# Text columns weighted inside the scores, text sums dropped, GpSimd work cut in thirds: a change to an early-fusion attention kernel

## The chip, the core and the metric

The kernel runs on one core of a Trainium2 chip. The metric is device time in microseconds (us) of one execution. Five engines work beside each other and meet at semaphores: TensorE (PE; its weight loads are listed as PEld), VectorE (DVE), ScalarE (ACT), GpSimd (POOL) and SyncE (SP), which issues most DMAs. TensorE's clock has two levels, 1.2 and 2.4 GHz; the profile shows the granted share as 0.50 and 1.00.

## The reference

For each of 8 batches an image gives 784 tokens of width 64 and a text gives 77. The image tokens stand three times in the sequence (`tokens = concat([q, k, tokens])`, all equal), the text tokens once. The sequence of 3*784 + 77 tokens then goes through one attention block and one feed-forward block:

```
scores = einsum("bhid,bhjd->bhij", q, k) * D ** (-0.5)
attn   = softmax(scores, axis=-1)
out    = einsum("bhij,bhid->bhjd", attn, v) * gate
```

The weighted sum runs over i, the rows of the softmax. The feed-forward block picks about half of the tokens by a routing weight (top-k, ties by order), passes them through a GELU network, and adds the result to the tokens.

## The kernel before

Equal tokens are computed once: the kernel works on NU = 861 unique tokens (784 + 77), and gives an image token its weight of three in the softmax's denominator and in the values. The unique tokens are cut into T = 7 tiles of P = 123 (112 image, 11 text), so columns of the text stand in each tile's last 11 places.

The batches run as a software pipeline in eight bodies: "first" (body 0), a loop of six "steady" bodies (1 to 6), and "last" (body 7), with a prologue before and an epilogue behind. A body has 14 steps, s0 to s13: two groups of four heads times seven tiles of rows. A step does, for each of four heads: TensorE's score product into one of three PSUM slots (`scores`, L1602: 512 and 350 columns), VectorE's negated row maximum (`maximum`, L1097), ScalarE's exponential with a running row sum (`exp_scores`, L892), which frees the slot. After the fourth score of step s TensorE multiplies the exponentials of step s-1 with the scaled values (`attend`, L1620) into `o_acc`. After most scores it also issues three bf16 products of zeros into spare columns of `o_acc` (`keep_busy`, L1609).

The scaled values need the softmax's denominator. With image columns counted three times it is (up to a factor of two) 1.5 times the row sum less the sum over text columns: VectorE sums the text columns of the step before (`text_sums`, L1108) and combines (`denominators`, L1114) behind the first maximum of a step, and takes the reciprocal (L1119) and scales the values (`scale_values`, L1124) behind the second.

Between the heads stand the jobs of the neighbouring batches, at hand-written places (step, head); a job takes a slot in the same rotation of three. Those that matter here:

- q and k of a group are evicted from PSUM by ScalarE (`evict_query_key`, L868, at (0,2), (1,0), (9,0), (9,2)), rounded to a high part, and GpSimd computes the low part (`low_part`, L364). SP then copies high and low parts into the layout that the scores read.
- GpSimd computes the argument of GELU (`gelu_arg`, L668 to L672), around s5 and s6, while VectorE compares routing weights (`compare`, L1164).
- The routing's threshold: GpSimd finds it (`find_edge`, L678), and at (12,3) VectorE marks tokens above and at the threshold (`tied_tokens`, L1180, L1181) and sums the marks of the latter (L1183). At (13,0) TensorE counts ties with that sum (job C6, `count_ties`, L1675) and VectorE picks the tokens (`selection`). At (13,1) TensorE embeds the patches of a later batch (job A3, `embed`, 28 small fp32 products, L1499).
- At (1,0) and (8,2) VectorE multiplies `o_acc` with the gate (`gate_output`, L1130).

Each engine runs its instructions in order, so a wait holds all that stands behind it.

```python
            def scores(body, b, s, h):
...
                for a, z in pieces(NU + 1):
                    ins = pe.matmul(j.tile[0:P, a:z], qs[g][:, h, t * P:(t + 1) * P], ks[g][:, h, a:z],
                                    start=True, stop=True)
                j.fill(ins)
```

## Time and profile before

| | |
|---|---|
| median of 3 runs | 1127.18 us (1125.48 to 1132.68) |
| the profiled execution | 1127.88 us, of which the span from first to last instruction is 1126.4 |
| mean granted TensorE clock | 0.869 |
| TensorE busy | 941.6 us (84%) |
| VectorE busy | 829.2 us (74%) |
| ScalarE busy | 688.8 us (61%) |
| GpSimd busy | 529.3 us (47%) |

A timeline row gives the start in us, the duration, the engine, the line of the kernel, the operation, what it writes and reads, its shape and count, and in brackets how long the engine was idle before it and what ended that. Consecutive equal instructions are merged into one row. The chain of waits goes back from the last instruction, at each step to what released it; its pieces add up to the span. "issue" in it is time with no cause in the profile, which here includes time in which an instruction had been issued and was held up.

### The profile page before, as it was taken

To read this page: it belongs to the slowest core of one execution; us is meant where nothing else is said; L and a number is where in the kernel's file an instruction comes from. 1 tells how busy PE (TensorE), PEld (TensorE's weight loads), DVE (VectorE), ACT (ScalarE), POOL (GpSimd) and SP (SyncE) were. 2 spreads that over 40 slices of the span, in tenths; PEclk is the share of its full clock that TensorE was granted. 3 is DMA by queue.
4 is the path that set the end of the run, shared out by engine and by line. 5 is a ranking of instruction groups with operands and counts; after the bars stand their busy time and mean duration, and the time that the engine had idled before them with its cause. 6 is when DMAs were issued, how large, how long until landed. Compare 5 with 4: busy or idle time off the path is not lost.

```text
span 1126.4 us, 18687 instructions
## 1 busy us (share of the span) xinstructions
PE 941.6 (84%) x5964; PEld 548.6 (49%) x5964; DVE 829.2 (74%) x1844; ACT 688.8 (61%) x1272; POOL 529.3 (47%) x535
## 2 busy tenths in 40 slices
PE   3578889889898898989889898989898998898764
PEld 2354445545554454545544455545555455445342
DVE  6326877887868967887878977787868877878724
ACT  3346587757766675657756685657756585666510
POOL 4555442861387408861377407861277605440230
PEclk9557899979989998979989897989979898999855
DMA  2135214220353023421253023320354023420000
GB/s 51 28 91 132 64 43 113 70 65 21 70 125 93 0 63 86 110 48 27 70 130 80 0 63 83 102 60 11 69 127 96 5 63 74 103 64 1 23 1 22
DMA packets 65082, 71.71 MB, mean 64 GB/s; under 512 B 44075, under 2 KB 48664, under 8 KB 65048
## 3 DMA queue, kind: packets, MB, share of 16 engines
q1 hardware_dynamic: 58340, 67.05, 24.9%
q0 software_dynamic: 4896, 3.05, 1.7%
q10 hardware_dynamic: 1812, 1.18, 0.5%
q8 instruction: 18, 0.29, 0.1%
q14 instruction: 16, 0.13, 0.0%
HBM read 9.65 MB, written 4.97 MB: 13 GB/s over the span
## 4 chain that ended last, share of the span: by engine, by line
PE 44%; DVE 28%; issue 12%; ACT 9%; POOL 5%; SPq 1%; DMA 1%; DVEq 0%; ACTq 0%; POOLq 0%
DVE negmax L1097 15%; PE o_acc L1620 11%; PE slot L1602 10%; PE slot L1499 8%; PE slot L1492 6%; ACT e_flat L892 5%; PE o_acc L1609 3%; PE slot L1486 3%; POOL rows_flat L572 2%; PE slot L1655 2%; DVE s_txt L1108 2%; ACT pn_flat L827 2%; DVE hi_q L1164 2%; SPq L396 1%; DVE tied L1181 1%
## 5 line engine op out<-in xcount | busy, mean ns | idle before, releaser
L892 ACT ACTIVATE e_flat<-slot,negmax 123x861 f32<-123x861 f32 x448 | 437.7, 978 | 305.7 <-DVE negmax L1097 303.6
L1097 DVE TENSOR_REDUCE negmax<-slot 123x1 f32<-123x861 f32 x448 | 466.1, 1048 | 169.9 <-PE slot L1602 165.3
L1602 PE MATMUL slot<-ks,qs 128*123 128x512 f32 (+1 forms) x896 | 315.4, 436 | 58.8 <-ACT e_flat L892 53.3
L1602 PEld LDWEIGHTS slot<-ks,qs 128*123 128x123 f32 x896 | 145.1, 199 | 176.4 <-ACT e_flat L892 92.0
L1620 PE MATMUL o_acc<-e_flat,vs 123*32 123x349 f32 (+1 forms) x1792 | 212.4, 596 | 7.0 <-DVE vs L1124 6.5
L572 POOL DMA_INDIRECT rows_flat<-in_L_txt_tables,ids_now x153 | 152.5, 997 | 60.2 <-issue 48.2
L1609 PE MATMUL o_acc<-blank 128*128 128x162 bf16 x1140 | 155.1, 248 | 0.0
L678 POOL PARTITION_ALL_REDUCE edge<-edge x8 | 3.1, 389 | 261.8 <-issue 261.8
L1609 PEld LDWEIGHTS o_acc<-blank 128*128 128x128 bf16 x1140 | 74.8, 103 | 84.1 <-issue 84.1
L1620 PEld LDWEIGHTS o_acc<-e_flat,vs 123*32 123x32 f32 x1792 | 50.9, 118 | 110.4 <-issue 93.0
L892 ACT ACTIVATION_READ_ACCUMULATOR e_flat<-slot,negmax 123x1 f32 x448 | 87.4, 195 | 0.0
L1492 PE MATMUL slot<-nT,wqkv 65*128 65x349 f32 (+1 forms) x128 | 59.0, 589 | 6.1 <-ACT e_flat L892 4.9
L1108 DVE TENSOR_REDUCE s_txt<-e_flat 123x4 f32<-123x308 f32 x112 | 52.2, 466 | 4.1 <-ACT e_flat L892 3.9
L1499 PE MATMUL slot<-w,pnT 96*112 96x64 f32 x252 | 45.3, 372 | 5.0 <-ACT e_flat L892 3.6
L1124 DVE TENSOR_TENSOR vs<-v,rden 123x128 f32<-123x128 f32 x112 | 46.3, 414 | 3.8
L1499 PEld LDWEIGHTS slot<-w,pnT 96*112 96x112 f32 x252 | 44.0, 284 | 6.3 <-ACT e_flat L892 4.7
L1114 DVE SCALAR_TENSOR_TENSOR den<-s_all,s_txt 123x4 f32<-123x4 f32 x112 | 42.2, 377 | 3.8
L1492 PEld LDWEIGHTS slot<-nT,wqkv 65*128 65x128 f32 x128 | 24.3, 207 | 27.6 <-issue 19.7
L364 POOL TENSOR_TENSOR lo_q<-rest_q,hi_q 128x861 f32<-128x861 f32 x15 | 30.3, 2018 | 13.7 <-ACT hi_q L758 13.2
L1486 PE MATMUL slot<-ident,x 112*64 112x112 f32 (+1 forms) x168 | 24.2, 291 | 13.9 <-DVE x L1337 9.4
L1492 PE MATMUL slot<-uT,wgate 65*128 65x512 f32 (+1 forms) x64 | 34.2, 668 | 0.7 <-ACT e_flat L892 0.7
L1492 PE MATMUL slot<-wT,wh 65*128 65x512 f32 (+1 forms) x64 | 29.9, 597 | 5.6 <-ACT e_flat L892 5.6
(231 smaller groups left out, 1363.9 us busy)
## 6 DMA issues: line engine op xcount, KB each, us to landing
qs<-hi_q SPq DMA_DIRECT2D x128, 107.6 KB
qs<-lo_q SPq DMA_DIRECT2D x128, 107.6 KB
ks<-hi_k SPq DMA_DIRECT2D x124, 107.6 KB
ks<-lo_k SPq DMA_DIRECT2D x124, 107.6 KB
patches<-in_x SPq DMA_DIRECT2D x114, 49.0 KB
out<-o_c SPq DMA_DIRECT2D x16, 196.0 KB
rows_flat<-in_L_txt_tables,ids_now POOLq DMA_INDIRECT x153
out<-o_c SPq DMA_DIRECT2D x8, 215.2 KB
```

The lines of the kernel that those rows point to most:

```text
L572: pool.indirect_dma_start(out=rows[:, n, :], out_offset=None, in_=p["L0_txt_tables"].rearrange("n r d -> (n r) d"), in_offset=bass.Indirec ...
L892: j.drain(act.activation(e[:, s % 2, h, :, :], j.tile[0:P, 0:NU].rearrange("p (t q) -> p t q", t=T), ACT.Exp, bias=negmax[:, s % 2, h:h + ...
L1097: dve.tensor_reduce(out=negmax[:, s % 2, h:h + 1], in_=j.tile[0:P, 0:NU], axis=AX.X, op=ALU.max, negate=True).then_inc(negmax_ready, 1)
L1108: chain(dve.tensor_reduce(out=s_txt[:, s % 2, :], in_=e[:, s % 2, :, :, PI:P], axis=AX.XY, op=ALU.add))
L1114: chain(dve.scalar_tensor_tensor(out=den[:, r, :], in0=s_all[:, r, :], scalar=1.5, in1=s_txt[:, r, :], op0=ALU.mult, op1=ALU.subtract))
L1124: dve.tensor_tensor(vs[:, r, :, :], v[g][:, t, :].rearrange("p (h d) -> p h d", h=HQ), rden[:, r, :].unsqueeze(2).to_broadcast([P, HQ, DH] ...
L1486: ins = pe.transpose(j.tile[0:cols, a:a + parts], src(t), ident[0:parts, 0:parts])
L1492: ins = pe.matmul(j.tile[0:rows_, a:z], weights, xT[:, a:z], start=True, stop=True)
L1499: ins = pe.matmul(j.tile[0:parts, t * D:t * D + D], xT[:, t * parts:(t + 1) * parts], weights, start=(i == 0), stop=(i == len(pairs) - 1))
L1602: ins = pe.matmul(j.tile[0:P, a:z], qs[g][:, h, t * P:(t + 1) * P], ks[g][:, h, a:z], start=True, stop=True)
L1609: pe.matmul(o_acc[:, NU + 1:2 * BANK], blank[:, 0:128], blank[:, :], start=False, stop=False)
L1620: ins = pe.matmul(o_acc[DH * h:DH * h + DH, a:z], vs[:, r, h, :], e[:, r, h, :, :].rearrange("p t q -> p (t q)")[:, a:z], start=(t == 0), ...
```

## The change

The text columns are moved behind the image columns in k, and with them in the scores, the exponentials and `o_acc` (columns 784 to 860). After the two score products TensorE adds -ln 3 to these 77 columns: a bf16 product of a 128x123 block of ones with a 128x77 block whose first three rows hold -ln 3 in three bf16 parts and whose other rows are zero. So the row sum of the exponential is the denominator, and `text_sums` and `denominators` go. The reciprocal moves behind the first maximum. The weights of the values become 1 and 1/3, and the output rows of text tokens are multiplied by 3 in `add_residual`.

To put the text columns last, the eviction of k and the gate's product each become two instructions, one for image and one for text columns. The low part and the argument of GELU run on GpSimd in three pieces of 287 columns. The marks of the routing are computed with an accumulated sum in the same instruction. The new constants are made on GpSimd in the prologue.

```diff
+        ones_rows = sb("ones_rows", [128, P], BF16)
+        minus_log3 = sb("minus_log3", [128, L], BF16)
...
+        SHORT = NU // 3
+
         def low_part(eng, k, turn):
 
             eng.wait_ge(hi_ready[k], turn + 1)
-            eng.tensor_tensor(lo[k][:, 0:NU], rest[k][:, :], hi[k][:, 0:NU].bitcast(F32), ALU.subtract).then_inc(lo_ready[k], 1)
+            for a in range(0, NU, SHORT):
+                z = a + SHORT
+                eng.tensor_tensor(lo[k][:, a:z], rest[k][:, a:z], hi[k][:, a:z].bitcast(F32), ALU.subtract).then_inc(lo_ready[k], 1)
...
+        def by_kind(a, z):
+
+            images_of = lambda x: x.rearrange("p (t q) -> p t q", q=P)[:, :, 0:PI]
+            texts_of = lambda x: x.rearrange("p (t q) -> p t q", q=P)[:, :, PI:P]
+            return ((images_of(a), z[:, 0:NI].rearrange("p (t q) -> p t q", q=PI)),
+                    (texts_of(a), z[:, NI:NU].rearrange("p (t q) -> p t q", q=PT)))
...
+            def weightings():
+
+                for n in range(3):
+                    step(pool.affine_select(out=minus_log3[:, :], in_=minus_log3[:, :], compare_op=ALU.not_equal,
+                                             fill=LOG3_PARTS[n], base=-n, pattern=[[0, L]], channel_multiplier=1))
+                pool.affine_select(out=out_weight[:, :], in_=out_weight[:, :], compare_op=ALU.is_gt, fill=3.0,
+                                   base=PI, pattern=[[0, 1]], channel_multiplier=-1).then_inc(weighting_ready, 1)
...
-                j.drain(copy(rest[k][:, :], j.tile[:, 0:NU]))
+                if k == "q":
+                    j.drain(copy(rest[k][:, :], j.tile[:, 0:NU]))
+                else:
+                    (src, dst), (src_text, dst_text) = by_kind(j.tile[:, 0:NU], rest[k][:, :])
+                    chain(copy(dst, src))
+                    j.drain(copy(dst_text, src_text))
...
-                chain(dve.tensor_reduce(out=s_txt[:, s % 2, :], in_=e[:, s % 2, :, :, PI:P], axis=AX.XY, op=ALU.add))
-
-            def denominators(s):
-
-                r = s % 2
-                chain.sync()
-                chain(dve.scalar_tensor_tensor(out=den[:, r, :], in0=s_all[:, r, :], scalar=1.5, in1=s_txt[:, r, :],
-                                               op0=ALU.mult, op1=ALU.subtract))
-
-            def reciprocals(s):
-                chain.sync()
-                chain(dve.reciprocal(rden[:, s % 2, :], den[:, s % 2, :]))
+                chain(dve.reciprocal(rden[:, s % 2, :], s_all[:, s % 2, :]))
...
-                chain(dve.tensor_scalar(above[:, :], above_cnt[:, :], edge[:, 1:2], None, ALU.is_lt))
-                chain(dve.tensor_scalar(tied[:, :], above_cnt[:, :], edge[:, 1:2], None, ALU.is_equal))
-                chain.sync()
-                dve.tensor_reduce(out=tied_sum[:, :], in_=tied[:, :], axis=AX.X, op=ALU.add).then_inc(tied_ready, 1)
+                chain(dve.tensor_scalar(above[:, :], above_cnt[:, :], edge[:, 1:2], 0.0, ALU.is_lt, ALU.add,
+                                        accum_out=above_sum[:, :]))
+                dve.tensor_scalar(tied[:, :], above_cnt[:, :], edge[:, 1:2], 0.0, ALU.is_equal, ALU.add,
+                                  accum_out=tied_sum[:, :]).then_inc(tied_ready, 1)
...
-                    ins = pe.matmul(j.tile[0:P, a:z], qs[g][:, h, t * P:(t + 1) * P], ks[g][:, h, a:z],
-                                    start=True, stop=True)
+                    pe.matmul(j.tile[0:P, a:z], qs[g][:, h, t * P:(t + 1) * P], ks[g][:, h, a:z], start=True, stop=(a == 0))
+                ins = pe.matmul(j.tile[0:P, NI:NU], ones_rows[:, :], minus_log3[:, :], start=False, stop=True)
                 j.fill(ins)
```

`gelu_arg` is cut into thirds in the same way as `low_part`, and `gate_output` into two by `by_kind`.

VectorE's order in a steady body from the last maximum of s12 to the second of s13, before (L1097 is the maximum, L1108 and L1114 the text sums and the denominator, L1180 to L1183 the marks):

```order
L1097 TENSOR_REDUCE negmax<-slot 123x1 [waits slot2_filled]
L1180 TENSOR_SCALAR above<-above_cnt,edge 123x7 [waits edge_ready]
L1181 TENSOR_SCALAR tied<-above_cnt,edge 123x7
L1183 TENSOR_REDUCE tied_sum<-tied 123x1 [waits dve_chain]
L328 REGISTER_ALU
L1097 TENSOR_REDUCE negmax<-slot 123x1 [waits slot0_filled]
L1108 TENSOR_REDUCE s_txt<-e_flat 123x4 [waits slot2_drained]
L1114 SCALAR_TENSOR_TENSOR den<-s_all,s_txt 123x4 [waits dve_chain]
L1189 COPY ties<-slot 123x2 [waits slot1_filled]
```

The same stretch of VectorE's order in the changed kernel (L1136 is the maximum, L1147 the reciprocal):

```order
L1136 TENSOR_REDUCE negmax<-slot 123x1 [waits slot2_filled]
L1210 TENSOR_SCALAR above,above_sum<-above_cnt,edge 123x7 [waits edge_ready]
L1212 TENSOR_SCALAR tied,tied_sum<-above_cnt,edge 123x7
L332 REGISTER_ALU
L1136 TENSOR_REDUCE negmax<-slot 123x1 [waits slot0_filled]
L1147 RECIPROCAL rden<-s_all 123x4 [waits slot2_drained]
L1219 COPY ties<-slot 123x2 [waits slot1_filled]
```

Two instructions with a second SBUF operand or a separate sum are gone between the maxima, and the reciprocal stands where the text sums stood.

TensorE's order around a score in s10 of a steady body, before (L1620 is the attention product, L1602 the score, L1609 the products of zeros):

```order
L1620 MATMUL o_acc<-e_flat,vs 32x512 [waits vs_ready]
L1620 MATMUL o_acc<-e_flat,vs 32x512 x3
L1620 MATMUL o_acc<-e_flat,vs 32x349 x4
L300 REGISTER_ALU
L1602 MATMUL slot<-ks,qs 123x512 [waits slot2_drained]
L1602 MATMUL slot<-ks,qs 123x350
L1609 MATMUL o_acc<-blank 128x162 x3
```

The same place in the changed kernel, where L1629 is the score and L1630 the new product:

```order
L1647 MATMUL o_acc<-e_flat,vs 32x512 [waits vs_ready]
L1647 MATMUL o_acc<-e_flat,vs 32x512 x3
L1647 MATMUL o_acc<-e_flat,vs 32x349 x4
L304 REGISTER_ALU
L1629 MATMUL slot<-ks,qs 123x512 [waits slot2_drained]
L1629 MATMUL slot<-ks,qs 123x350
L1630 MATMUL slot<-minus_log,ones_rows 123x77
L1636 MATMUL o_acc<-blank 128x162 x3
```

The product of 77 columns stands between a score and the products of zeros, behind all 448 scores, and it is the one that tells VectorE that the slot is full.

## Rows read from the trace of the kernel before

**Rows 1.** Chain of waits, the page's shares of the span by line.
```profile
DVE negmax L1097 15%; PE o_acc L1620 11%; PE slot L1602 10%; PE slot L1499 8%; PE slot L1492 6%; ACT e_flat L892 5%; PE o_acc L1609 3%; PE slot L1486 3%; POOL rows_flat L572 2%; PE slot L1655 2%; DVE s_txt L1108 2%; ACT pn_flat L827 2%; DVE hi_q L1164 2%; SPq L396 1%; DVE tied L1181 1%
```

**Rows 2.** Timeline of one step without jobs, s11 of the last body.
```profile
1043.91 1.05 DVE L1097 TENSOR_REDUCE negmax<-slot 123x1 f32<-123x861 f32 x1 [0.83 <-PE slot L1602]
...
1045.00 0.98 ACT L892 ACTIVATE e_flat<-slot,negmax 123x861 f32<-123x861 f32 x1 [0.82 <-DVE negmax L1097]
...
1046.12 0.66 PE L1602 MATMUL slot<-ks,qs 128*123 128x512 f32 x2 [0.70 <-ACT e_flat L892]
...
1046.97 1.66 PE L1620 MATMUL o_acc<-e_flat,vs 123*32 123x512 f32 x16
...
1049.26 1.05 DVE L1097 TENSOR_REDUCE negmax<-slot 123x1 f32<-123x861 f32 x1 [0.41 <-PE slot L1602]
```

**Rows 3.** Timeline, end of s12 and start of s13 in body 3.
```profile
554.39 0.65 PE L1602 MATMUL slot<-ks,qs 128*123 128x512 f32 x2
554.64 2.04 DVE L1181 TENSOR_SCALAR tied<-above_cnt,edge 123x7 f32<-123x7 f32 x1
554.65 2.00 POOL L364 TENSOR_TENSOR lo_q<-rest_q,hi_q 128x861 f32<-128x861 f32 x1
...
556.81 1.05 DVE L1097 TENSOR_REDUCE negmax<-slot 123x1 f32<-123x861 f32 x1
556.93 0.37 PE L1675 MATMUL slot<-tied_sum,before 123*123 123x1 f32 x2 [1.66 <-DVE tied_sum L1183]
...
559.02 5.49 PE L1499 MATMUL slot<-w,pnT 96*112 96x64 f32 x28 [0.78 <-ACT e_flat L892]
```

**Rows 4.** Timeline, the same instruction in the last body.
```profile
1054.24 0.22 DVE L1181 TENSOR_SCALAR tied<-above_cnt,edge 123x7 f32<-123x7 f32 x1
```

**Rows 5.** Stretches: length; busy us (count) of PE, PEld, DVE, ACT, POOL; clock; DMA.
```profile
555.00:569.90 14.90, 12.46 (x72) 8.81 (x70) 8.72 (x21) 4.91 (x10) 12.25 (x11) 0.66 0.56 132
1054.60:1062.40 7.80, 4.76 (x38) 2.32 (x35) 6.48 (x20) 4.80 (x10) 4.02 (x4) 1.00 0.08 27
```

**Rows 6.** Timeline, the embedding's products in s13 of body 0.
```profile
185.24 2.90 PE L1499 MATMUL slot<-w,pnT 96*112 96x64 f32 x28
```

**Rows 7.** Stretches, s0 of bodies 2, 3, 5: length, L1114's busy us, clock, DMA.
```profile
317.50:324.40 6.90, 0.16 (x1) 1.00 0.31 57
441.00:450.30 9.30, 1.09 (x1) 0.82 0.33 56
...
696.90:705.60 8.70, 0.48 (x1) 0.80 0.31 54
```

**Rows 8.** One line's instructions: count, duration ns min/median/max, first and last start.
```profile
L1114 DVE SCALAR_TENSOR_TENSOR den<-s_all,s_txt x112: 161/164/2005, 95.3 to 1063.0; 123x4 f32<-123x4 f32 x112
L1164 DVE TENSOR_SCALAR hi_q<-route,w_tok x16: 654/660/2420, 239.4 to 1096.2; 123x861 bf16<-123x861 f32 x16
L1181 DVE TENSOR_SCALAR tied<-above_cnt,edge x8: 224/2044/2048, 302.4 to 1113.8; 123x7 f32<-123x7 f32 x8
```

**Rows 9.** Chain of waits in order of time: start, us, piece.
```profile
184.53 0.23 PE o_acc L1609 x3
...
437.13 0.43 PE o_acc L1609 x3
```

**Rows 10.** Groups of instructions: count | busy us, mean ns of one | idle before.
```profile
L1609 PEld LDWEIGHTS o_acc<-blank 128*128 128x128 bf16 x1140 | 74.8, 103 | 84.1 <-issue 84.1
L1114 DVE SCALAR_TENSOR_TENSOR den<-s_all,s_txt 123x4 f32<-123x4 f32 x112 | 42.2, 377 | 3.8
L892 ACT ACTIVATION_READ_ACCUMULATOR e_flat<-slot,negmax 123x1 f32 x448 | 87.4, 195 | 0.0
L364 POOL TENSOR_TENSOR lo_q<-rest_q,hi_q 128x861 f32<-128x861 f32 x15 | 30.3, 2018 | 13.7 <-ACT hi_q L758 13.2
```

**Rows 11.** Timeline, the denominator in s6 of body 3.
```profile
497.38 2.00 DVE L1114 SCALAR_TENSOR_TENSOR den<-s_all,s_txt 123x4 f32<-123x4 f32 x1
```

**Rows 12.** Timeline of GpSimd in the prologue, one of its constants.
```profile
43.47 0.29 POOL L550 TENSOR_SCALAR_AFFINE_SELECT images<-images 128x123 f32<-128x123 f32 x1
```

More of the change, by code:

```diff
@@ L667, in gelu_arg @@
                 Job(body, f"C{3 + g}", c).wait_drained(pool)
-                chain(pool.tensor_tensor(hT[g][:, :], hz[g][:, :], hz[g][:, :], ALU.mult))
+                parts = [slice(a, a + SHORT) for a in range(0, NU, SHORT)]
+                for c_ in parts:
+                    chain(pool.tensor_tensor(hT[g][:, c_], hz[g][:, c_], hz[g][:, c_], ALU.mult))
                 chain.sync()
-                chain(pool.tensor_scalar(hT[g][:, :], hT[g][:, :], 0.044715, 1.0, ALU.mult, ALU.add))
+                for c_ in parts:
+                    chain(pool.tensor_scalar(hT[g][:, c_], hT[g][:, c_], 0.044715, 1.0, ALU.mult, ALU.add))
                 chain.sync()
-                pool.tensor_tensor(hT[g][:, :], hT[g][:, :], hz[g][:, :], ALU.mult).then_inc(gelu_arg_ready, 1)
+                for c_ in parts[:-1]:
+                    chain(pool.tensor_tensor(hT[g][:, c_], hT[g][:, c_], hz[g][:, c_], ALU.mult))
+                chain.sync()
+                c_ = parts[-1]
+                pool.tensor_tensor(hT[g][:, c_], hT[g][:, c_], hz[g][:, c_], ALU.mult).then_inc(gelu_arg_ready, 1)
             def find_edge(b):
@@ L1129, in gate_output @@
                 dve.wait_ge(av_done, b * STEPS + T * (g + 1))
-                dve.scalar_tensor_tensor(out=og[g][:, :], in0=gate[g][:, :], scalar=1.0, in1=o_acc[:, 0:NU],
-                                         op0=ALU.add, op1=ALU.mult).then_inc(o_drained, 1)
+                for (gated, o), (out_, _) in zip(by_kind(gate[g][:, :], o_acc[:, 0:NU]), by_kind(og[g][:, :], o_acc[:, 0:NU])):
+                    dve.scalar_tensor_tensor(out=out_, in0=gated, scalar=1.0, in1=o, op0=ALU.add, op1=ALU.mult)\
+                        .then_inc(o_drained, 1)
             def add_residual(body, c, b):
@@ L1615, in attend @@
                 if t == 0:
[L1617 removed]
+                    wait(pe, o_drained, 2 * (2 * b + s // T))
                 for a, z in pieces(NU):
```

44 lines of the change are left out of this document (24 added, 20 removed).

## The prediction

> **What bounds the kernel now.** I read the page's chain of waits first. No engine holds it alone: the longest line is VectorE's row maximum with 15% of the span, and the next are TensorE's, the attention product with 11% and the scores with 10% [rows 1]. The text sums, which the change removes, hold 2%. So the question is where in a batch each engine ends last, and I read the timeline step by step.
>
> In a step without jobs of other batches the loop is TensorE's: maximum at 1043.91, exponential at 1045.00, the freed slot is filled with the fourth score at 1046.12, the attention product starts at 1046.97, the next step's first score follows it, and its maximum comes at 1049.26 [rows 2]. That is 5.35 us, and VectorE idles 0.41 us at its end. The text sum, which follows the first maximum, is not on this loop; both scores on it get the new product.
>
> Elsewhere VectorE ends last, and above all because it is held up. The mark `tied` takes 0.22 us on seven numbers in the last body [rows 4], but 2.04 us in body 3, where it starts 0.01 us before a GpSimd subtraction of 2.00 us and ends with it [rows 3]. Its median over eight is 2044 ns [rows 8]: six steady bodies pay. `den`, on four numbers, has a median of 164 ns and a maximum of 2005; its mean is 377 [rows 8, 10]. So 112 * (377 - 164) = 24 us of its 42 us are waiting. The comparisons on L1164 take 660 or up to 2420 ns [rows 8].
>
> The third thing to see is what such a wait does to TensorE. In body 3 it idles 1.66 us for the sum of `tied` and 0.78 us more for an exponential, and its embedding then takes 5.49 us [rows 3]; in body 0, which has no such wait, the same 28 products take 2.90 us [rows 6]. The stretch from 555.0 to 569.9 has a granted clock of 0.66, a mix of the two levels of 1.2 and 2.4 GHz, and the last body's s13, with the ties' count and the selection but without the embedding, lasts 7.80 us at 1.00 [rows 5]. It is the same in s0: with `den` at 0.16 us the step lasts 6.90 us at a clock of 1.00; with `den` at 1.09 or 0.48 us it lasts 9.30 or 8.70 us at 0.82 or 0.80 [rows 7]. I looked at seven bodies: three are like the first of these rows, four like the others.
>
> **The change part by part.** The sum is made against the profiled execution's 1127.9 us, 0.7 us (0.06%) above the median of the runs.
>
> *The new product, +24 us.* It runs 448 times. Nothing in the trace adds 77 columns, so I bound it by the products of zeros, of 162 columns and with a weight load of about the same size. Three take 0.23 us on the chain at 2.4 GHz and 0.43 us at 1.2 GHz [rows 9], 0.077 and 0.143 us each. By columns alone 77/162 of that is 0.036 and 0.068 us. I take 0.08, near the upper end, since the next weight load has only 77 columns to hide behind. How many lie on the path: two a step, as in the step above, make 224; all would make 448. Steps with much TensorE work (s6, s7, s9) have all four on it; I take 300. 300 * 0.08 = 24 us, with ends of 224 * 0.036 = 8 us and 448 * 0.143 = 64 us. Less than nothing is possible only through the clock, which is priced below.
>
> *The marks without their wait, -10 us.* The first score of s13 starts at 554.39 and takes 0.65 us, so its maximum could begin at 555.1; it begins at 556.81 [rows 3]. 1.7 us in six bodies is 10 us. The form with an accumulated sum is not in this trace. If it is held up like the old one, it now meets a piece of a third of 2018 ns [rows 10], about 0.7 us, and saves 1.7 - 0.7 = 1.0 us each, 6 us in all. The Trainium skill (SBUF — State Buffer, section Who interferes with whom) says that VectorE and GpSimd exclude each other for a whole instruction over one port pair, and that a tensor_scalar which also writes its accumulator does not take the pair. The waits above agree with the first half; no run here shows the second. By that rule the term is the full 10 us, otherwise 6.
>
> *The clock in s13, -12 us.* Without the 1.66 us of idling TensorE may hold 2.4 GHz there. The embedding would save 5.49 - 2.90 = 2.6 us and the scores and attention product behind it about 1 us; VectorE's work for the selection, which the last body also does within its 7.80 us, takes back some. I take 3 us a body and four bodies of six, for an idle piece before the embedding stays. Ends: 0 and 6 * 3.6 = 22 us.
>
> *Step 0, -7 us.* The four long ones are 9.1 us over 6.90. `den` is gone, and the reciprocal reads one small operand. The scaling of the values still reads two and can still be held up there; I take three quarters. Ends: 0 and 9.
>
> *The text sums on the chain, -11 us.* 2% of the span is 22 us [rows 1]. Half is given back: where the second maximum comes sooner, ScalarE's exponential of the first head, 0.98 + 0.195 us [rows 2, 10], is late next. Ends: 0 and 22.
>
> *Other waits of `den`, -4 us.* Of the 24 us of waiting some 3 stand in s0 [rows 7] and six times 1.8 us in s6 of the steady bodies [rows 11], where TensorE has its own work; half of the other 10 would be 5, and I take 4. *Thirds against the comparisons, -3 us:* the second comparison of s5 waits 2.42 - 0.66 = 1.76 us in each of the six [rows 8]; a shorter GpSimd piece shortens each, but it can cut in once before every comparison. I take 0.5 us a body; ends are +3 and -10.
>
> *Small costs, +4 us net.* GpSimd makes seven more constants in the prologue, which it holds up: 7 * 0.29 [rows 12] is at most 2 us. Sixteen second evictions cost at most a small ScalarE instruction, 0.195 us [rows 10], sixteen gate pieces about 0.2 us; half of each on the path is 3 us. The epilogue loses its own text sum and denominator, -1 us. The thirds delay a low part by two fixed costs; SP is busy placing the part before for longer than that, so I count nothing, and if that cover is missing, 0.4 us times 16.
>
> Sum: 24 - 10 - 12 - 7 - 11 - 4 - 3 + 4 = -19, so 1127.9 - 19 = 1109 us.
>
> **The rivals.**
>
> *A: the clock holds everywhere.* TensorE gets 448 more products and fewer stalls, so the stretches at 1.2 GHz in s13 go in all six bodies (-6 more) and those around s5 and s6 in most (about 1.7 us in six bodies, -10): 1109 - 16 = 1093 us. For it speaks that every s0 without a stall runs at 1.00 [rows 7]; against it that s5 and s6 have waits which only get shorter.
>
> *B: the stalls go, but the clock doesn't follow.* The embedding stays at 5.49 us and ScalarE takes all that the text sums leave: +12 and +6 make 1127 us, no change. For it: 0.78 us of the idling before the embedding had another cause [rows 3].
>
> *C: the product is dearer than its columns, and the kernel is slower.* Its place is between the score and the slot's semaphore. If its weight load, 0.103 us for the load of the zeros [rows 10], stands in the open beside 0.08 to 0.10 us of the product, each costs about 0.2 us, 300 cost 60 us instead of 24, and the time is 1109 + 36 = 1145 us. All else saves 43 us, so it decides from 43/300 = 0.14 us a score. Against it: the load can run during the 350 columns of the score before it. The Trainium skill (TensorE: Matmul & The Clock Gate, section Weight-path perf modes) grants the fast weight load only to 128 weight columns. The product loads 123; the zeros, which load 128, show 103 ns in the mean, and no row tells the two loads apart. By that rule, with the load in the open, the sum would be rival C's.
>
> **How the numbers follow.** The forecast of 1109 us gets 0.45 (own range 1097 to 1121), A 0.2, B 0.2, C 0.15. A measurement of this kernel tells a change from none at about 1%, 11 us, so faster is below 1116. Faster: A whole, and the forecast's range up to 1116, three quarters of 0.45: 0.55 with a little of B. Same: the rest of the forecast, most of B, a little of C: 0.28. Slower: C beyond 1138 and a little of B: 0.17. The range leaves out about a tenth at each end: from 1082, where A finds still more clock, to 1142, where C's price is met.
>
> **What would show it.** Right: `tied` near 0.2 us in steady bodies, no TensorE idling before the ties' count, embedding products near 2.9 us in at least four of six, s0 near 7 us everywhere, and a step without jobs near 5.35 + 2 * 0.08 = 5.5 us. Wrong: a step without jobs above 5.7 us (C); the embedding still at 5 us (B); `tied` with the accumulated sum still above 0.5 us; or scaling of the values held up where `den` was, so that s0 stays at 9 us.

## The result, and the profile after

| | kernel before | changed kernel |
|---|---|---|
| median of 4 runs each | 1126.33 us | 1080.74 us (1077.12 to 1084.41) |
| ratio, 95% interval | 1 | 0.9606 (0.9571 to 0.9642) |
| profiled execution, span | 1126.4 us | 1075.4 us |
| granted TensorE clock over the span | 0.869 | 0.909 |

The change is faster by 45.6 us. The direction and the marks were forecast, the size was not: 19 us were, and 1080.74 lies 1.3 us below the range. Profiled executions are used for places, medians for amounts; the 51 us between the two spans are more than the 45.6 us, as the profiled execution of the changed kernel was the fastest of its four. Ratios and their intervals leave out executions more than 1.5% above the fastest of their kernel (two of four in e9, one of four in e11, one of six in e18), medians do not.

The page's shares of the chain of waits, by engine for the kernel before:

```profile
PE 44%; DVE 28%; issue 12%; ACT 9%; POOL 5%; SPq 1%; DMA 1%; DVEq 0%; ACTq 0%; POOLq 0%
```

and by engine and line for the changed kernel:

```profile
PE 36%; issue 19%; POOL 18%; DVE 15%; ACT 6%; SPq 3%; DMA 2%; DVEq 1%; ACTq 1%; POOLq 0%
PE slot L1629 8%; PE o_acc L1647 8%; DVE negmax L1136 7%; POOL rows_flat L598 6%; PE slot L1519 6%; PE slot L1526 5%; ACT e_flat L931 3%; SPq L411 3%; PE slot L1682 2%; PE slot L1513 2%; PE o_acc L1636 2%; POOL lo_q L372 2%; DMA ks<-lo_k 2%; PE slot L1616 2%; POOL rows_flat L609 1%
```

The row maximum fell from 15% of the span [rows 1] to 7%, VectorE from 28 to 15. GpSimd, which I had off the chain except as the engine that holds VectorE up, went from 5 to 18%: its gathers (L598) are the fourth line. The new product L1630 is not among the lines.

**Where the time went.** I measured each step in both timelines, from the start of its first maximum to that of the next step's, and added the six steady bodies (1 to 6). Behind the @ is the mean granted clock of the stretch.

```
us of six bodies   s0         s1-s2  s3-s4       s5-s6       s7-s11  s12   s13
before             47.9@0.89  96.4   117.7@0.93  127.9@0.78  250.3   47.2  76.6@0.62
after              47.9@0.86  93.4   131.8@0.89   97.3@1.00  250.3   36.7  69.0@0.83
difference          0.0       -3.0   +14.1       -30.6         0.0  -10.5  -7.6
```

That is -37.6 us. Body 0 adds -1.0, the last body -7.9, the epilogue -5.1 and the prologue +0.6: -51.0, the difference of the spans. Three things are to be seen: s12 gave what was forecast, s5 and s6 gave most of the whole, and s3 and s4 took 14 us back.

The end of s12 and the start of s13 in body 3, timeline of the changed kernel, against [rows 3]:

```profile
537.19 0.21 DVE L1212 TENSOR_SCALAR_CACHE_REDUCE tied<-above_cnt,edge 123x7 f32<-123x7 f32 x1
537.31 2.31 POOL L372 TENSOR_TENSOR lo_q<-rest_q,hi_q 128x287 f32<-128x287 f32 x3
537.57 0.66 PE L1629 MATMUL slot<-ks,qs 128*123 128x512 f32 x2
...
538.31 1.05 DVE L1136 TENSOR_REDUCE negmax<-slot 123x1 f32<-123x861 f32 x1 [0.90 <-PE slot L1630]
538.32 0.31 PE L1702 MATMUL slot<-tied_sum,before 123*123 123x1 f32 x2
...
540.52 2.97 PE L1526 MATMUL slot<-w,pnT 96*112 96x64 f32 x28 [0.94 <-ACT e_flat L931]
```

`tied` takes 0.21 us, TensorE no longer idles before the ties' count, the maximum waits for the score and not for VectorE's mark, and the embedding takes 2.97 us where it took 5.49. Over the whole execution, the lines' own rows (count, ns min/median/max):

```profile
L1212 DVE TENSOR_SCALAR_CACHE_REDUCE tied<-above_cnt,edge x8: 214/216/219, 294.9 to 1063.0; 123x7 f32<-123x7 f32 x8
L1152 DVE TENSOR_TENSOR vs<-v,rden x112: 276/282/1602, 98.0 to 1016.8; 123x128 f32<-123x128 f32 x112
L1194 DVE TENSOR_SCALAR hi_q<-route,w_tok x16: 654/749/1207, 237.2 to 1044.6; 123x861 bf16<-123x861 f32 x16
```

The mark never waits. The comparisons are held up to 1207 ns where it was 2420 [rows 8], and the scaling of the values (L1152) still is, up to 1602 ns. s5 and s6 of body 3 by stretch (columns as in [rows 5]), before:

```profile
485.60:507.50 21.90, 19.27 (x93) 9.19 (x91) 20.02 (x36) 11.10 (x20) 16.34 (x14) 0.69 0.04 8
```

and after:

```profile
474.00:490.40 16.40, 14.56 (x104) 8.95 (x103) 16.06 (x34) 10.10 (x18) 15.05 (x22) 1.00 0.09 22
```

In both VectorE is busy nearly throughout (20.02 of 21.90, 16.06 of 16.40 us, the time in which GpSimd holds it up included): it sets the end there. The clock went from 0.69 to 1.00, and TensorE's work takes 4.7 us less though it has 11 more instructions.

What took time back is waiting for GpSimd. In s3 and s4 of the six bodies TensorE idles 15.5 us for GpSimd's norms of w (10.0) and of x (5.5); in the kernel before it never waits for them there. GpSimd works through one list per body: the edge of the selection, the hub, two low parts, nine gathers, the output, the norm of x, nine gathers, the norm of w. Its timeline in the changed kernel: first the end of the list that began in body 2, in s3 of body 3, with what TensorE waits for; then the beginning of the next list, late in body 3:

```profile
452.96 0.97 POOL L598 DMA_INDIRECT rows_flat<-in_L_txt_tables,ids_now  x1 [0.30 <-issue]
453.96 0.29 POOL L620 TENSOR_SCALAR ve_w<-mv_w 123x7 f32<-123x7 f32 x1
...
455.93 0.95 POOL L642 TENSOR_TENSOR w<-w,rstd_w 123x448 f32<-123x448 f32 x1
...
457.12 1.61 PE L1513 MATMUL slot<-ident,w 123*64 123x123 f32 x7 [2.11 <-POOL w L642]
...
527.69 0.38 POOL L711 PARTITION_ALL_REDUCE edge<-edge  x1 [30.64 <-issue]
534.99 1.14 POOL L680 TENSOR_TENSOR h_all<-h_all,u 123x448 f32 x1 [6.92 <-issue]
...
537.31 2.31 POOL L372 TENSOR_TENSOR lo_q<-rest_q,hi_q 128x287 f32<-128x287 f32 x3
539.58 2.29 POOL L372 TENSOR_TENSOR lo_k<-rest_k,hi_k 128x287 f32<-128x287 f32 x3
542.09 1.19 POOL L598 DMA_INDIRECT rows_flat<-in_L_txt_tables,ids_now  x1 [0.22 <-issue]
```

There is no gap between the last gather and the norm of w, and TensorE idles 2.11 us for it: s3 of this body takes 12.0 us, where 7.4 is the least seen. The other end of the same list are the low parts: the next body's scores wait until SP has placed them. The chain of waits at the end of body 3 (start, us, piece):

```profile
546.56 3.35 DMA ks<-lo_k
549.91 0.12 issue
550.04 0.65 PE slot L1629 x2
550.69 0.04 PE slot L1630
...
551.92 0.07 PE slot L1630
```

That step 0 takes 10.4 us. The last two rows are the new product on the chain, 0.04 us at 2.4 GHz and 0.07 at 1.2.

### The profile page after: what moved, and what is told of

Its sections match the earlier page's. It is cut to its first block, busy times and chain, and to the rows that moved or that the text cites. A ratio compares the mean times of both kernels' runs of the same rounds, so it can differ in the third digit from the quotient of the medians.

```text
span 1075.4 us, 19591 instructions
## 1 busy us (share of the span) xinstructions
PE 903.2 (84%) x6412; PEld 592.2 (55%) x6412; DVE 730.6 (68%) x1648; ACT 690.4 (64%) x1288; POOL 554.5 (52%) x692
## 4 chain that ended last, share of the span: by engine, by line
PE 36%; issue 19%; POOL 18%; DVE 15%; ACT 6%; SPq 3%; DMA 2%; DVEq 1%; ACTq 1%; POOLq 0%
PE slot L1629 8%; PE o_acc L1647 8%; DVE negmax L1136 7%; POOL rows_flat L598 6%; PE slot L1519 6%; PE slot L1526 5%; ACT e_flat L931 3%; SPq L411 3%; PE slot L1682 2%; PE slot L1513 2%; PE o_acc L1636 2%; POOL lo_q L372 2%; DMA ks<-lo_k 2%; PE slot L1616 2%; POOL rows_flat L609 1%
## 5 line engine op out<-in xcount | busy, mean ns | idle before, releaser
L1136 DVE TENSOR_REDUCE negmax<-slot 123x1 f32<-123x861 f32 x448 | 466.1, 1047 | 227.6 <-PE slot L1630 223.1
L1629 PE MATMUL slot<-ks,qs 128*123 128x512 f32 (+1 forms) x896 | 310.4, 429 | 49.1 <-ACT e_flat L931 39.3
L1629 PEld LDWEIGHTS slot<-ks,qs 128*123 128x123 f32 x896 | 141.2, 193 | 157.8 <-issue 72.1
L1647 PE MATMUL o_acc<-e_flat,vs 123*32 123x349 f32 (+1 forms) x1792 | 199.0, 563 | 2.8 <-DVE vs L1152 2.3
L598 POOL DMA_INDIRECT rows_flat<-in_L_txt_tables,ids_now x153 | 153.1, 1001 | 58.2 <-issue 48.0
L1636 PE MATMUL o_acc<-blank 128*128 128x162 bf16 x1140 | 145.2, 237 | 0.0
L1630 PE MATMUL slot<-minus_log,ones_rows 128*123 128x77 bf16 x448 | 90.3, 202 | 0.0
L1636 PEld LDWEIGHTS o_acc<-blank 128*128 128x128 bf16 x1140 | 79.1, 99 | 9.9
L1630 PEld LDWEIGHTS slot<-minus_log,ones_rows 128*123 128x123 bf16 x448 | 62.7, 140 | 22.8
L1152 DVE TENSOR_TENSOR vs<-v,rden 123x128 f32<-123x128 f32 x112 | 43.6, 389 | 0.0
L372 POOL TENSOR_TENSOR lo_q<-rest_q,hi_q 128x287 f32<-128x287 f32 x45 | 34.6, 799 | 14.1 <-ACT hi_q L792 13.5
L1526 PE MATMUL slot<-w,pnT 96*112 96x64 f32 x252 | 34.3, 308 | 7.1 <-ACT e_flat L931 5.6
L1526 PEld LDWEIGHTS slot<-w,pnT 96*112 96x112 f32 x252 | 33.0, 220 | 8.4 <-ACT e_flat L931 6.8
L372 POOL TENSOR_TENSOR lo_k<-rest_k,hi_k 128x287 f32<-128x287 f32 x45 | 34.7, 799 | 1.3 <-ACT hi_k L792 1.3
```

Source lines behind the costliest of these rows:

```text
L372: eng.tensor_tensor(lo[k][:, a:z], rest[k][:, a:z], hi[k][:, a:z].bitcast(F32), ALU.subtract).then_inc(lo_ready[k], 1)
L598: pool.indirect_dma_start(out=rows[:, n, :], out_offset=None, in_=p["L0_txt_tables"].rearrange("n r d -> (n r) d"), in_offset=bass.Indirec ...
L1136: dve.tensor_reduce(out=negmax[:, s % 2, h:h + 1], in_=j.tile[0:P, 0:NU], axis=AX.X, op=ALU.max, negate=True).then_inc(negmax_ready, 1)
L1152: dve.tensor_tensor(vs[:, r, :, :], v[g][:, t, :].rearrange("p (h d) -> p h d", h=HQ), rden[:, r, :].unsqueeze(2).to_broadcast([P, HQ, DH] ...
L1526: ins = pe.matmul(j.tile[0:parts, t * D:t * D + D], xT[:, t * parts:(t + 1) * parts], weights, start=(i == 0), stop=(i == len(pairs) - 1))
L1630: ins = pe.matmul(j.tile[0:P, NI:NU], ones_rows[:, :], minus_log3[:, :], start=False, stop=True)
```

## The experiments

e1 to e4, e7, e9 to e11, e13, e14, e17 and e18 start from the changed kernel, e5, e6, e8, e12, e15 and e16 from the kernel before. Each time is compared with the kernel before on the same chip; 1% is 11 us. In the table + means that a part of the change is in; in e4 the denominators' operation is out and the text sums are back.

```
                      sums out  marks  thirds  product  median us  ratio (95%)
e12                      -        -      -       +      1122.96    0.9977 (0.9947-1.0006)
e15                      -        +      -       -      1115.15    0.9936 (0.9911-0.9961)
e16                      -        +      +       -      1108.03    0.9863 (0.9827-0.9899)
e5                       +        -      -       -      1110.95    0.9858 (0.9805-0.9911)
e9                       +        -      -       +      1107.5     0.9768 (0.9695-0.9842)
e2                       +        +      -       +      1081.72    0.9628 (0.9574-0.9682)
e3                       +        -      +       +      1081.2     0.9584 (0.955-0.9619)
e1                       +        +      +       -      1081.86    0.9599 (0.956-0.9637)
e14                      +        +      +       -      1082.38    0.965  (0.9613-0.9687)
e13, the change again    +        +      +       +      1081.9     0.9641 (0.9606-0.9677)
e4                  den only      +      +       +      1093.87    0.9703 (0.9661-0.9744)
```

Stretches as above, of the runs that the text compares by them:

```
        s0     s1-s2  s3-s4  s5-s6       s7-s11  s12   s13
e1      40.5   93.1   135.8  103.9@0.94  248.8   36.4  71.5
e2      54.5   96.9   117.1  101.4@0.95  250.3   36.7  66.6
e3      40.9   93.6   135.6   98.0@0.98  250.4   38.6  70.8
e4      41.8   96.2   140.3  103.4@0.92  250.4   36.7  68.9
e5      56.1   91.9   122.8  117.5@0.81  248.8   47.2  80.4
e6      43.5   95.5   117.1  127.2@0.76  250.5   45.3  75.8
e7      45.1   93.2   112.8  101.2@0.98  251.5   36.7  93.5
e8      41.9   94.6   117.5  124.9@0.86  250.8   36.4  99.4
e9      56.9   93.2   119.7  114.4@0.83  250.4   47.0  76.2
e10     41.1   97.8   121.8  103.6@0.93  250.4   36.7  68.6
e12     48.8   94.4   120.3  125.9@0.82  251.4   46.7  78.1
e13     45.4   94.5   133.9   98.6@1.00  250.2   36.7  67.8
e14     44.8   94.9   134.7   96.8@1.00  255.1   36.4  68.2
e15     43.3   96.0   136.5  127.9@0.77  250.0   36.7  68.6
e16     43.5  103.9   131.5  110.1@1.00  253.1   36.4  72.0
e17     41.2   94.2   127.3   94.9@0.99  250.2   36.7  65.4
```

Each line is one execution. Three pairs are the same kernel (the change and e13, e1 and e14, e10 and e17): they differ by up to 9 us in s5 and s6, and by up to 6 us in the other columns. Smaller differences between two lines prove nothing alone.

### The product: e1, e12, e13, e14

e1 and e14 leave the product out:

```diff
-    pe.matmul(j.tile[0:P, a:z], qs[g][...], ks[g][...], start=True, stop=(a == 0))
-ins = pe.matmul(j.tile[0:P, NI:NU], ones_rows[:, :], minus_log3[:, :], start=False, stop=True)
+    ins = pe.matmul(j.tile[0:P, a:z], qs[g][...], ks[g][...], start=True, stop=True)
```

> The changed kernel without its new product on the scores (left out: the -ln 3 on the text columns, so text keys weigh as much as image keys). The forecast priced the product at +24 us: then this run ends near 1081 - 24 = 1057 us. Theory now: the product hardly stands on the path, because the steps without jobs of other batches (s10 to s12 in the steps' table) are at most 0.1 us longer than before; 112 steps at 0.05 to 0.1 us make 6 to 11 us: 1070 to 1075 us. Rival: the product costs nothing at all or even helps to hold the clock: 1081 us or more.

0.9599 beside 0.9606 for the change: no difference. The 6 to 11 us of my theory were a miss, the rival held. With more rounds and the change on the same chip:

> The changed kernel once more, as it is, to stand beside e14 on one chip: 1077 to 1084 us.

> The kernel of e1 once more (left out: the -ln 3). Theory now: in steps that nothing holds up the product costs 0.06 to 0.08 us (s9 10.54 against 10.60, s11 5.29 against 5.36), two products of 0.036 us, the share of their columns; some half of the steps are such, so 4 us, at most 112 * 0.07 = 8 us: 1072 to 1078 us. Forecast: 24 us, 1057 us.

0.965 without, 0.9641 with it. The difference is 0.1% with an uncertainty of 0.5% (the two intervals' half widths, squared and added); the 24 us of the forecast would be 2.1%. So the 24 us are excluded; my 4 us did not show either, but they are too few to be told from none.

What it costs where nothing else waits is a step without jobs, s11 of the last body, by its first maximum and the next step's, in e1:

```profile
1005.52 1.05 DVE L1136 TENSOR_REDUCE negmax<-slot 123x1 f32<-123x861 f32 x1 [0.82 <-PE slot L1629]
...
1010.81 1.05 DVE L1136 TENSOR_REDUCE negmax<-slot 123x1 f32<-123x861 f32 x1 [1.08 <-PE slot L1629]
```

and in the changed kernel:

```profile
998.73 1.05 DVE L1136 TENSOR_REDUCE negmax<-slot 123x1 f32<-123x861 f32 x1 [0.89 <-PE slot L1630]
...
1004.08 1.05 DVE L1136 TENSOR_REDUCE negmax<-slot 123x1 f32<-123x861 f32 x1 [1.15 <-PE slot L1630]
```

5.29 and 5.35 us: 0.06 us for two products. s7 to s11, which few waits disturb, say the same (248.8 and 250.3, 0.05 us a step; the 255.1 of e14 come from two bodies in which the clock fell to 0.92). The kernel before has 5.35 too [rows 2]: dropping its text sum gave back what the product takes, as e5, without the sums and without the product, has 248.8 too, and e12, with both, 251.4.

e12 adds a product of that shape, of zeros, to the kernel before:

```diff
+ins = pe.matmul(j.tile[0:P, NI:NU], blank[:, 0:P], blank[:, 0:NU - NI], start=False, stop=True)
```

> The kernel before plus a product of the same shape on every score, of the zeros that the products of zeros use (77 columns, 128 rows, bf16): adds nothing to the scores. Forecast: +24 us, 1150 us. Theory now: 0 to 8 us, 1126 to 1134 us, since VectorE ends last where the body is slow. Rival (the added work holds the clock): below 1120 us.

0.9977: nothing, as the theory said. The forecast's price is refuted from both sides.

### Sums, marks and thirds, singly and together: e2 to e6, e9, e15, e16

e2: `SHORT = NU // 3` becomes `SHORT = NU`, so low parts and GELU arguments are whole. e3: the two marks and their sum as they were. e4: the text sums added, read by nobody.

> The changed kernel with GpSimd's low parts and its three operations of each GELU argument whole again. The forecast gave the thirds 3 us: 1084 us. Theory now: VectorE's waits for GpSimd in s5 and s6 stood on the path; with whole operations the scaling of the values, the SiLU product and the second comparison meet pieces of 1.6 to 2 us there again, about 2 us in each of seven bodies, and the clock with it: 1092 to 1100 us. Rival: what went in s5 and s6 is the denominator and the text sums, and the thirds only cost their fixed parts and delay the placing: 1074 to 1081 us.

> The changed kernel with the two marks and the separate sum of before. Theory and forecast agree on the wait: s12 was 1.7 us longer in six bodies, 10 us; the clock behind it: s13 is 1.25 us shorter in the mean of six bodies, 7 us, where the forecast had 12. So 1098 us, by the forecast 1103. With pieces of a third of 2 us the old marks may be held up for 0.7 us alone: then 1085 us.

> The changed kernel plus the text sums of before, without the denominators' operation: 112 sums of 0.47 us on VectorE behind the first maximum, read by nobody. Forecast: the sums are worth 11 us on the path: 1092 us. Theory now: in steps where VectorE ends last (s5, s6, s13) 0.47 us counts in full, in the others nothing: 3 * 8 * 0.47 = 11 us and some clock, 1092 to 1097 us. Rival: what went in s5 and s6 was the denominators' wait alone: 1081 to 1084 us.

Either part can go and the time stays. e2 is a miss for the theory, while the forecast's 3 us can't be told from none; e3 is a miss for theory and forecast, and near the 1085 us of a mark that waits for one third. e3 shows why for its part; the mark meets a third now (the row of `tied` in e3):

```profile
L1211 DVE TENSOR_SCALAR tied<-above_cnt,edge x8: 221/842/846, 297.9 to 1072.5; 123x7 f32<-123x7 f32 x8
```

0.84 us, not 2.04 [rows 8], and s12 grows by 0.3 us a body. e4 costs 12 to 13 us against the change in the medians, 0.6 to 1.0% in the ratios, as the forecast's term of the text sums and the theory had it.

e9 takes both parts away; e5 asks what the end of the sums gives alone:

```diff
-text_sums(body, b, last); denominators(last); ...; reciprocals(last)
+reciprocals(body, b, last)     # rden = 1 / s_all
```

> The changed kernel with whole GpSimd operations and the two old marks with their separate sum, so both parts that ran singly in e2 and e3. Theory now: each part alone is enough (with thirds an old mark waits 0.84 us at most, with the new form it does not wait at all), so both undone bring back marks of 2 us, the idling of TensorE behind them and half of the clock in s13 and s0: s12 7.7, s13 13 us, 1100 to 1111 us, as in e5, which lacks both and the product. Rival (GpSimd's chain takes everything that happens from s12 to s4): 1081 to 1086 us, and then e5 is slow because it lacks the product.

> The kernel before without its text sums and the denominators' operation; the reciprocal reads the sums of the exponential, in the place that it has after the change (left out: text keys weigh 1 like image keys, as the 1.5 and the text sums do not enter). No product, old marks, whole GpSimd operations. Theory now: this one edit carries the change. GpSimd's chain from the edge of the selection to the norm of w (some 50 us) sets the stretch from s12 to s4, so savings there come back as waits in s3 and s4, and only those from s5 to s11 count: 30 us in s5 and s6 in six bodies, some 6 in the last body and the epilogue: 1085 to 1095 us. By the forecast's terms (-11 text sums, -4 other waits, -7 step 0, -1 epilogue): 1103 us. Rival (the marks and the thirds carry the rest, the parts add up): 1105 to 1115 us.

e9 gives 0.9768 from two of its four executions, and a median of 1107.5 us over all four. So marks and thirds together are worth 1.3% (against e13, in the ratios) to 2.3% (in the medians), though neither is worth anything beside the other: the theory that each alone is enough held. e5 gives 1.4%, half or less of what its theory said; that theory fell, and the rival's 1105 to 1115 us held.

e6 replaces the denominators' operation by one that never waits, and keeps the text sums:

```diff
-dve.scalar_tensor_tensor(out=den, in0=s_all, scalar=1.5, in1=s_txt, op0=mult, op1=subtract)
+dve.reciprocal(den, s_all)
```

> The kernel before with the operation on two operands that makes the denominators replaced by a reciprocal of the sums, which no row shows held up by GpSimd (160 to 180 ns); the text sums stay. Left out: the weights, and values are multiplied by the sums instead of divided. If the denominators' waits for GpSimd carried the gain of s5 and s6: 24 us of waiting go, s0 and s6 lose 1.8 to 2 us in six bodies, and the clock follows: 1100 to 1108 us. If the length of the text sums did: 1118 to 1126 us.

0.9932 (0.99 to 0.9963), 7.6 us; the 1116.1 us lie between the two forecasts, nearer the second. s0 lost 4.4 us, s5 and s6 nothing (127.2 against 127.9). That does not show that the wait of [rows 11] cost nothing there, for it did not go away. Here are VectorE's rows at this place, in the kernel before and in e6:

```profile
499.30 0.66 DVE L1164 TENSOR_SCALAR lo_q<-route,w_tok 123x861 bf16<-123x861 f32 x1
...
493.74 0.18 DVE L1114 RECIPROCAL den<-s_all 123x4 f32<-123x4 f32 x1
493.95 2.23 DVE L1163 TENSOR_SCALAR lo_q<-route,w_tok 123x861 bf16<-123x861 f32 x1
```

The denominator no longer waits for GpSimd's operation of 2.0 us, and the comparison behind it waits in its place, 2.23 us instead of 0.66. So VectorE's hold-ups have to be counted together. This is its time in s5 and s6 of the six bodies: its own work, the time in which it was held up (what an instruction took beyond the shortest of its form in that trace, where that is over 0.1 us), and its idle time.

```
         length  own work  held up  idle
before    127.9    90.1     28.5     9.3
e6        127.2    90.6     27.8     8.8
e15       127.9    90.4     26.7    10.8
e16       110.1    90.1     17.1     2.9
e5        117.5    82.9     19.9    14.7
e9        114.4    82.8     19.0    12.6
e2        101.4    82.2     17.0     2.2
after      97.3    82.4     13.0     1.9
```

Of the 30.6 us that the change takes from s5 and s6, 7.7 are VectorE's own work (the text sums and the denominators), 15.5 are hold-ups and 7.4 are idle time. The idle time is mostly waiting for TensorE's scores (6.6 of 9.3 us before, 12.6 of 14.7 in e5), and it goes with the clock: in e5 the one body of six at a clock of 1.00 takes 16.8 us for s5 and s6, the other five, at 0.75 to 0.83, take 19.0 to 20.9.

Then the marks and the thirds on the kernel before:

> The kernel before with the marks in the form with an accumulated sum alone. Forecast's terms: the wait of 10 us and the clock behind it of 12 us: 1126 - 22 = 1104 us. Theory now: the marks carry these terms and the thirds add nothing to them, but s13 is followed by a step 0 with the denominators' wait and GpSimd's chain takes part of it back: 1104 to 1112 us. Rival (most comes only together with the end of the sums): 1116 to 1124 us.

> The kernel before with the new marks and GpSimd's operations in thirds; text sums and denominators stay, no product. Forecast's terms: 10 + 12 + 3 us, and half of the denominators' waits: 1097 to 1101 us. Theory now: as e15, 5 us less at most, since a third still holds the denominators' operation up for 0.7 us: 1100 to 1108 us. Rival (the thirds alone shorten every wait of s5 and s6): 1090 to 1096 us.

e15 gives 0.6% (1115.15 us, just under the rival's figure; theory and forecast missed) and e16 1.4% (1108.03 us, the upper end of the theory's). The stretches say where it goes. In e15 s12, s13 and s0 lose 23 us (10.5 + 8.0 + 4.6), as forecast for them, and s3 and s4 gain 18.8. TensorE waits for GpSimd there, 9.9 us in three of the bodies; GpSimd's last gather and TensorE's wait in body 2 of e15:

```profile
339.54 0.97 POOL L573 DMA_INDIRECT rows_flat<-in_L_txt_tables,ids_now  x1 [0.30 <-issue]
...
343.70 1.30 PE L1488 MATMUL slot<-ident,w 123*64 123x123 f32 x7 [2.14 <-POOL w L617]
```

In e16 s5 and s6 lose 17.8, s3 and s4 still gain 13.8. So the thirds do shorten s5 and s6, by 3 us a body where I had 0.5; in the whole time e16 is 0.7% below e15, 8 us.

### GpSimd's list: e7, e8, e10, e17, e18

e7 and e8 move nine gathers to where GpSimd idles, in front of the search for the edge:

```diff
+    Job(body, "C5", b).wait_drained(pool)
+    gather(b + 2, range(0, NS // 2))
     find_edge(b - 1)
     make_hub(b + 1)
     low_part(pool, "q", 2 * b + 2); low_part(pool, "k", 2 * b + 2)
-    gather(b + 2, range(0, NS // 2))
```

> The changed kernel with GpSimd's nine gathers of the batch after next moved from behind the low parts to before the search for the edge, where GpSimd idles some 30 us in each body (a wait for the FFN's output, which frees their buffer, is added). Theory now: GpSimd's chain from the edge to the norm of w is 9 us shorter, so s3 falls from 12 to 7.4 us and s4 from 12 or 13.5 to 10.5 in the six steady bodies: 131.9 us of s3 and s4 become 107, 1081 - 24 = 1057 us. Rival (s3 and s4 are long for TensorE's or VectorE's own work, and GpSimd only looks late): 1078 to 1083 us.

> The same move in the kernel before. Theory now: its s12 to s2 are longer and GpSimd's chain nearly hides in them; s3 of 7.8 to 9.4 us falls to 7.4 and s4 a little: 7 to 10 us, 1117 to 1120 us. If GpSimd's chain bound before as it does after: 1100 us. If it has no part in either: 1124 to 1128 us.

e7: 0.9769 (0.9715 to 0.9823), slower than the change, a miss for theory and rival; e8: 1.0009 (0.9982 to 1.0037), no change. s3 and s4 did fall, to 112.8 us in e7, but s13 grew from 69.0 to 93.5 (in e8 from 76.6 to 99.4, so an unchanged time there does not say that the list has no part in it). Rows of e7, of GpSimd and then of TensorE:

```profile
529.09 0.97 POOL L598 DMA_INDIRECT rows_flat<-in_L_txt_tables,ids_now  x1 [0.30 <-issue]
...
543.41 1.12 POOL L680 TENSOR_TENSOR h_all<-h_all,u 123x448 f32 x1 [7.12 <-issue]
...
547.96 2.29 POOL L372 TENSOR_TENSOR lo_k<-rest_k,hi_k 128x287 f32<-128x287 f32 x3
...
555.99 0.65 PE L1631 MATMUL slot<-ks,qs 128*123 128x512 f32 x2 [1.22 <-DMA ks<-lo_k]
```

The gathers take 1.27 us each from start to start, not 0.97, end at 530.06 and push the edge back; low parts and keys come late. I had followed one end of the list only. e10 takes the low parts out of it instead:

```diff
+    low_part(pool, "q", 2 * b + 2); low_part(pool, "k", 2 * b + 2)
     find_edge(b - 1)
     make_hub(b + 1)
-    low_part(pool, "q", 2 * b + 2); low_part(pool, "k", 2 * b + 2)
     gather(b + 2, range(0, NS // 2))
```

> The changed kernel with the two low parts of the next batch's first quad (six GpSimd pieces, 4.7 us) moved from behind the hub to before the search for the edge, where GpSimd idles and their inputs are there (high part of k done at 518.65, candidates at 521.5 in body 3). Theory now: GpSimd's serial chain candidates, edge, hub, low parts, gathers, norms is what sets 121 us a body, through two ends: the placed keys that the next s0 waits for, and the norm of w in s3. Both come 4.7 us sooner: s0 6.8 in every body, s3 and s4 about 4 us shorter in five bodies: 1055 to 1062 us. Rival (another loop sets the 121 us): 1076 to 1083 us.

> e10 once more, as it is, to stand beside e18 on one chip: 1060 to 1072 us, with its interval below that of the changed kernel (1077 to 1084).

```profile
512.92 2.30 POOL L372 TENSOR_TENSOR lo_q<-rest_q,hi_q 128x287 f32<-128x287 f32 x3 [17.61 <-ACT hi_q L793]
518.98 2.31 POOL L372 TENSOR_TENSOR lo_k<-rest_k,hi_k 128x287 f32<-128x287 f32 x3 [3.76 <-ACT hi_k L793]
528.03 0.38 POOL L711 PARTITION_ALL_REDUCE edge<-edge  x1 [6.74 <-issue]
535.18 1.13 POOL L680 TENSOR_TENSOR h_all<-h_all,u 123x448 f32 x1 [6.77 <-issue]
```

These rows of e10 show both low parts done at 521.3 and the hub where it was. 0.9469 (0.9389 to 0.9549) in e10, 0.9449 (0.9418 to 0.948) in e17, 1062.43 us: 13 to 19 us below the change in the medians, 1.4 to 1.9% in the ratios. e10's 1067.47 us missed the 1062 of its theory, and the rival's 1076 to 1083 is excluded. s0 is 6.8 to 7.2 us in every steady body of e17. So the list does set part of the time. e18 moves three gathers more into the gap between the two low parts:

> e10 with three of the nine gathers also before the search for the edge, between the low part of q (done at 515.2 in body 3 of e10) and that of k (from 519.0), where GpSimd idles 3.8 us; three gathers are 3 * 1.27 = 3.8 us, so the search for the edge is not later. Theory: what GpSimd does behind the edge is 3.8 us shorter, of which 1.4 us go into its wait for the statistics of x: 2.4 us in five bodies, 10 to 14 us below e17, 1053 to 1060 us. Rival (other waits set the time by now): within 4 us of e17.

0.939 (0.9353 to 0.9428), 1056.73 us, 6 us below e17: the time is the one expected, the step from e17 is less than the 10 to 14 us. With the two intervals it is 1 to 12 us, so the rival (within 4 us) is not excluded. It is the fastest kernel of this study, 66 us below the one before on its chip.

At last e11, e10 without the product:

> e10 without the new product (left out: the -ln 3, as in e1). If e1 showed no price only because GpSimd's chain set the time, the product shows its price here: by the steps without jobs (0.05 to 0.1 us each) 6 to 11 us below e10, by the forecast 24 us below. If it is hidden in any case: as e10 within 4 us.

0.948 (0.9428 to 0.9531), 1064.0 us, beside 0.9469 and 1067.47 us for e10: no price that can be seen. The four times of each spread over 16 to 17 us, too wide to tell 6 us from none; 24 us would have shown.

## Why the prediction was right in direction and wrong in size

**The product, +24 us: the step that failed.** I took 0.08 us for each, "near the upper end", on the ground that the next weight load has only 77 columns to hide behind, and 300 of 448 on the path. On the chain it is 0.04 us at 2.4 GHz, the share of its columns and my lower bound, and two a step are 0.06 us where TensorE ends last. That is at most 112 * 0.06 = 7 us, in stretches where the text sum's removal gives as much back (I had said that the sum is not on that loop), and nothing in the time (e1, e12, e14). A step without jobs takes 5.35 us as before, where I named 5.5 as a sign of being right. Put at nothing, my own sum gives 1085 us, 4 us from the median. Rival C was further off still: the load, 135 ns in the median here, runs beside the score before it. The Trainium skill (TensorE: Matmul & The Clock Gate, section Weight-path perf modes) keeps the fast load for 128 columns. The profile agrees, as the loads of the zeros, of 128 columns, take 99 ns in the mean and these of 123 columns 140, but it decides nothing here.

**The marks, -10 us: right.** s12 lost 10.5 us. The Trainium skill (SBUF — State Buffer, section Who interferes with whom) says that the form with an accumulator does not take the shared port pair. The trace agrees: `tied` takes 214 to 219 ns in all eight places, in six of them while a GpSimd operation runs, where the old form takes up to 846 in e3. What this gave was taken back elsewhere: e15, with the marks alone, gains 7 us, and e3, without them, loses nothing.

**The clock in s13, -12 us: right in kind.** The embedding takes 2.97, 3.40, 2.97, 3.33, 4.60 and 3.97 us in the six bodies, 11.2 us less than before in all; the stretch's clock rose from 0.62 to 0.83, and it lost 7.6 us.

**Step 0, -7 us: failed.** `den` is gone and four bodies have 6.8 to 6.9 us, but in bodies 2 and 4 step 0 takes 10.2 and 10.4: TensorE waits for placed keys, and the clock is down (0.67 in body 2). I had costed the placing as covered by SP. Its cover was the length of s12 and s13: the low parts of k are done 9.6 to 9.9 us after the start of s12 before (bodies 1 to 5) and 9.7 to 10.2 us now, while s12 and s13 together went from 19.7 to 21.0 us to 17.0 to 18.3. With the low parts earlier (e17) every step 0 has 6.8 to 7.2 us.

**Thirds, -3, other waits of `den`, -4, text sums, -11: too small together.** s5 and s6 alone lost 30.6 us. I put the waits of s6 aside because TensorE "has its own work" there; VectorE, busy 20.02 of 21.90 us, had no slack, and TensorE's clock was down to 0.78 in these steps. I also priced the waits one by one, and they are not separate: with `den` out of the way the next comparison waits (e6). What counted was VectorE's whole load there, work and hold-ups together: the thirds are worth 18 us in these steps (e16 against e15), the end of the sums 10 (e5). Rival A came nearest here: the clock of s5 and s6 did go to 1.00, as it said.

**What the sum lacked:** a floor. From s12 to s4 GpSimd's list runs in series with the rest, so 14 us of what s12 and s13 give come back in s3 and s4. e15 shows it at its purest, with 23 us saved and 19 returned; e10 and e17 (121.8 and 127.3 us in s3 and s4, against 131.8 and 133.9) show that a shorter list lowers it. That the total came within 4 us of my sum without the product is thus luck, as errors cancel: s5 and s6 some 20 us too small and the last body and the epilogue some 10, the return, step 0 and the rest of s13 some 25 us not seen.

**What stays open.** The end of the sums alone gives 16 us, marks and thirds alone 15, all together (e1, e14) 39 to 45 by the ratios: some 10 us more than the parts, where the ratio of each run is uncertain by 4 to 6 us. The clock fits: s5 and s6 run at 0.81 in e5 and at 1.00 after, and five bodies of e5 take 16.6 us more than they would at the pace of its sixth. But no run changes the clock alone, and none shows why it stays up with marks or thirds alone once the sums are gone (101.4 us in e2, 98.0 in e3) and not without both (114.4 in e9).

## What to carry to other kernels

Where its weight load fits beside a longer product ahead of it, an added product cost its columns alone here; look for the step in which TensorE ends last before multiplying by a count. A saving on one engine is worth what the next serial list lets through: before adding up stretches, follow every in-order engine once around the loop, even one that idles for some 24 us of it, and see at both ends of its list what waits for it. A wait taken from one instruction can come back on the next, so count what holds an engine up over a whole stretch. Idle time in such a list is the place to put the work that others wait for (e10), as long as what stands behind it is not pushed back (e7).

## What was not expected of the hardware

The search for the edge is shown with 0.38 us, but holds GpSimd for some 13.4 us: in e7 the last gather ends at 530.06 and the hub starts at 543.41, and in the changed kernel it lies between the candidates, done at 521.5, and the hub at 534.99.

```profile
521.33 0.16 DVE L1205 TENSOR_REDUCE edge<-cand 123x1 f32<-123x7 f32 x1
```

So part of the 30.64 us of idle time that the timeline shows before the search is the search itself: GpSimd's last operation before it ends at 497.05 (30.64 us before 527.69), so what is idle until the candidates are done is some 24 us. A gather of 0.97 us occupies 1.27 us of GpSimd's list. A third of a low part takes 0.80 us and three of them 2.31, against 2.02 for the whole.
